# The two point-cloud loops: four engines' steps written out, TensorE's loop kept

## The chip, the cores and the metric

One core of a Trainium2 chip runs the whole program. The metric is the device time of one execution in microseconds (us). Five engines work side by side, each with its own stream of instructions: TensorE (PE in the profile; its weight loads have a row of their own, PEld), VectorE (DVE), ScalarE (ACT), GpSimd (POOL) and SyncE (SP), which only issues DMAs here. They meet at semaphores: an instruction raises one when it is done, another engine waits for a count.

## The reference

The model is a chain of six stages on an activation `x` of 2 x 64 x 1024 numbers: a quantised product, a state-space mixer, a mixture of low-rank experts, a point-cloud stage, a block-sparse linear layer and a gated feed-forward network. Each stage normalises `x` and adds its result to it. Only the fourth is touched. It sorts 1024 points along four space-filling curves, and for each point takes a window of ten neighbours on each curve; a small attention runs over each window, twice (layer 1 and layer 2, with other weights):

```python
scores = jnp.einsum('bihd,bjhd->bhij', qh, qh) / np.float32(np.sqrt(headdim))
attn = jax.nn.softmax(scores, axis=-1)
out = jnp.einsum('bhij,bjhd->bihd', attn, qh).reshape(B * N, k, total)
fused = out @ W_lin.T + b_lin
...
h1 = jnp.einsum('oc,bnkc->bonk', W_conv1, g1)
h1 = _lrelu(_instance_norm(h1, (2, 3)))
feats1 = h1.max(axis=-1)
```

`qh` holds, for a point and its ten neighbours, the differences between neighbour and point. After the attention come a linear map folded with a convolution, statistics over all points, and the maximum over the ten neighbours.

## The kernel before

`build` calls the stages one after the other. `stage_point_cloud` calls `stage_cloud_layer` twice. A layer first sorts its points and then runs its main work in `STEPS` = 43 steps of 24 points; a step is spread over all engines, and the engines work on different steps at once.

What an engine does in a step is a function `step(it, lagged)` in its own part of `stage_cloud_layer`; `lagged(n)` names the step n before. In the order of the data: POOL subtracts each point from its neighbours (`differences`, L2050, three steps ahead; X, of which two of four buffers stand in hT). PE makes the scores (`scores`, L1591 a mask, L1599 64 small products into two PSUM banks) once VectorE has freed those banks. VectorE takes the maximum (`shift`, L1907) and subtracts it (L1909), ScalarE the exponential (L1803), VectorE sums and inverts (`denominators`, L1938, L1940), POOL multiplies (`normalise`, L2068). The result is split into a high half (ScalarE, L1787) and a low half (POOL, L2076; in layer 1 VectorE and ScalarE take a quarter of it, L1919, L1796). Two steps later VectorE turns it (`turn`, L1931), and SyncE places it with four DMAs, a quarter of the partitions each, in the tile PT (`place`, L1528). Four steps later PE multiplies it with the rows (`weighted_rows`, L1619), ScalarE copies the output from PSUM (`unload`, L1779) and issues the DMA that turns X into rows (`turn_rows`, L1810). Five steps later PE does the linear products (`linear`, L1640 and L1648, in layer 2 L1644), and six steps later VectorE takes statistics and the maximum over neighbours (`reduce`, L1889, L1895).

`walk` (L1477) lays the steps out on each engine. Steps 0 to 7 are written out, then a loop of the hardware (`Fori`, L1481) runs 8 rounds of four steps (`PHASES` = 4), and steps 40 to 48 are written out again; the last ones only finish lagged work. POOL writes out steps 0 to 3 and 36 on instead. Within the loop the step number stands in a register: a buffer's place and a semaphore's count that depend on it are worked out by the engine's sequencer. All five engines have such a loop.

```python
with eng.Fori(first // PHASES, (STEPS - last) // PHASES) as four:
    for ph in range(PHASES):
        body(four * PHASES + ph, lambda lag, ph=ph: (four * PHASES + (ph - lag), (ph - lag) % PHASES))
```

Of the kernel before, what the change touches and what calls it, by code (L numbers as in the profile page):

```python
# [1246 lines left out]
STEPS = -(-N // STEP)  # L1247
# [11 lines left out]
PHASES = 4  # L1259
FIRST = 2 * PHASES  # L1260
LAST = 3
# [4 lines left out]
TURN_LAG, PV_LAG, LINEAR_LAG, REDUCE_LAG = 2, 4, 5, 6  # L1266
# [141 lines left out]
def stage_cloud_layer(nc, k, dr, c, layer):  # L1408
    O = C * layer
    nb = 1 if layer == 1 else B  # L1410
    with ExitStack() as ctx:
# [62 lines left out]

        block = ctx.enter_context(nc.Block())

        def walk(eng, body, first=FIRST, last=LAST):  # L1477

            for it in range(first):
                body(it, lambda lag, it=it: (it - lag, (it - lag) % PHASES))  # L1480
            with eng.Fori(first // PHASES, (STEPS - last) // PHASES) as four:  # L1481
                for ph in range(PHASES):
                    body(four * PHASES + ph, lambda lag, ph=ph: (four * PHASES + (ph - lag), (ph - lag) % PHASES))
            for it in range(STEPS - last, STEPS + REDUCE_LAG):
                body(it, lambda lag, it=it: (it - lag, (it - lag) % PHASES))

        inside = lambda it: not isinstance(it, int) or 0 <= it < STEPS
        draining = lambda it: isinstance(it, int) and it >= STEPS - LAST
# [4 lines left out]
        @block.sync  # L1493
        def _(sp):
            if layer == 1:
                sp.wait_ge(n.stat, n.stats(6))
            sp.dma_start(c.rows_kept, src[:, :]).then_inc(c.kept, 16)
            sp.wait_ge(c.kept, 16 * layer)
            for first, count, copied in ((0, SOON, s_soon), (SOON, N - SOON, s_cc)):
                for a in range(2):  # L1500
                    for b in range(B):
                        for r in range(2):
                            at = b * C + (a * 2 + r) * CH
                            sp.dma_start(c.fTr[r * C:(r + 1) * C, a * B + b, first:first + count],
                                         bass.AP(tensor=c.rows_kept.tensor, offset=c.rows_kept.offset + at * N + first,
                                                 ap=[[0, NM], [N, CH], [1, count]])).then_inc(copied, 16)
            if layer == 1:
                sp.dma_start(c.conv_2[:, :], dr["conv3_last"]).then_inc(c.conv3_in, 16)
                for b in range(B):
                    rows = slice(b * C, (b + 1) * C)  # L1510
                    sp.dma_start(c.conv_d[rows, :, rows], dr["conv3_diag"]).then_inc(c.conv3_in, 16)
            if layer == 2:
                sp.wait_ge(s_f16, f160 + 2)
                for to in range(2):
                    for b in range(B):
                        sp.dma_start(c.both[to * C:(to + 1) * C, b, :], c.f16[b * C:(b + 1) * C, :]).then_inc(s_both, 16)

            def place(it, ph):

                if not inside(it):  # L1520
                    return
                u = ph % 2
                sp.wait_ge(s_turned, t0 + it + 1)
                if draining(it):
                    sp.wait_ge(s_PV, t0 + it - 1)
                for q in range(2 if draining(it) else 4):
                    quad = slice(32 * q, 32 * q + 32)
                    sp.dma_start(c.PT[u][quad, q], c.PC[u][quad]).then_inc(s_PT[u], 16)  # L1528

            walk(sp, lambda it, lagged: place(*lagged(0)))  # L1530

        @block.tensor
        def _(pe):
# [117 lines left out]
            def step(it, lagged):  # L1651
# [6 lines left out]
                weighted_rows(*lagged(PV_LAG))  # L1658
                linear(*lagged(LINEAR_LAG))

            walk(pe, step)
            if layer == 2:

                pe.wait_ge(c.conv3_in, 16 * (1 + B))
# [21 lines left out]
        def _(act):  # L1686
# [125 lines left out]
            def step(it, lagged):  # L1812
# [10 lines left out]
                    edges(it)  # L1823
                place_half(*lagged(TURN_LAG))

            walk(act, step)
            for b in range(nb):
                act.wait_ge(s_end, nb)
                sc.activation(c.stdb[:, b:b + 1], c.mvb[:, b, 1:2], ACT.Sqrt, bias=k.eps[:, 0:1]).then_inc(s_std, 1)
# [12 lines left out]
        def _(v):  # L1842
# [119 lines left out]
                        vec.tensor_copy(early[:, 4:5], c.partial[:, b, 0:1]).then_inc(s_part, 1)  # L1962
                        vec.tensor_scalar(early[:, 5:6], c.partial[:, b, 1:2], float(EARLY * COLS), None, ALU.mult).then_inc(s_part, 1)

            walk(v, step)

            v.wait_ge(s_red, t0 + STEPS)
            v.wait_ge(s_part, part0 + 4 * nb)
# [46 lines left out]
        def _(pool):  # L2015
# [67 lines left out]
            first_differences()  # L2083
            for it in range(1, AHEAD):
                differences(it, it)
            walk(pool, step, PHASES, LAST + PHASES)
            if layer == 2:

                pool.wait_ge(k.wt_in, 16)
# [106 lines left out]
```

## Time and profile before

| what | value |
|---|---|
| median of the runs | 991.23 us (991.07 to 992.38) |
| profiled execution | 990.41 us, its span from first to last instruction 988.8 us |
| mean granted TensorE clock | 0.988 of full speed |
| busy, share of the span | PE 923.1 us (93%), DVE 737.8 us (75%), ACT 405.3 us (41%), POOL 441.9 us (45%) |
| instructions in the profile | 36916 |
| steps of layer 1, first scores to last | 501 to 661 us |
| steps of layer 2 | 712 to 889 us |

In the rows of the profile a line begins with the engine or with the line of kernel.py ("L1889"), the operation and the tiles "out<-in". A time in brackets, "[0.36 <-issue]", is how long the engine stood idle just before, and what ended that; "issue" means that no semaphore explains it. Work on registers, waits and branches of a sequencer have no rows. PEclk is the granted clock as a share of full speed.

### The profile page before, as it was taken

Reading aid. Unit: us, or ns where it says so; the run is one execution under the profiler, and the core shown is the slowest. Engines: PE = TensorE matmul, PEld = TensorE weight load, DVE = VectorE, ACT = ScalarE, POOL = GpSimd, SP = SyncE. Lnnn points to the kernel's source line nnn. Section 1 sums busy time; section 2 is a strip of 40 time slices with the busy share of each in tenths; the row PEclk is TensorE's granted clock in tenths of the full one; section 3 lists DMA queues with packets and bytes.
Section 4 is the critical chain, followed back from the end, with each engine's and each line's share of the span. In section 5 each row is a group of like instructions: output and inputs, shape, how many; then the busy total and the mean of one; then the engine's idle time right before and its main releaser. Section 6 shows DMA issues by size and latency. Waiting matters only on the chain. (4 is left out here: it accounts for less than half of the span.)

```text
span 988.8 us, 36916 instructions
## 1 busy us (share of the span) xinstructions
PE 923.1 (93%) x15278; PEld 702.3 (71%) x15279; DVE 737.8 (75%) x1974; ACT 405.3 (41%) x722; POOL 441.9 (45%) x410
## 2 busy tenths in 40 slices
PE   4899899999999999999978988889979999999998
PEld 2799879696969697865975666657955666665695
DVE  7697747956666484887968999997879999997410
ACT  6343414141423333211355666654354555554010
POOL 1101212630212212020099899980499999986000
PEclk9999999999999999999998999999989999999999
DMA  9997787877887796566247666682356555562650
GB/s 365 407 408 286 262 327 270 319 291 281 305 307 301 255 329 250 186 257 256 106 75 132 129 148 138 138 146 67 103 105 126 127 126 124 127 127 51 261 250 22
DMA packets 148961, 204.95 MB, mean 207 GB/s; under 512 B 99409, under 2 KB 101137, under 8 KB 148498
## 3 DMA queue, kind: packets, MB, share of 16 engines
q1 hardware_dynamic: 55058, 172.06, 49.2%
q10 hardware_dynamic: 91392, 23.34, 14.8%
q0 software_dynamic: 2432, 8.42, 2.3%
q8 instruction: 59, 0.97, 0.4%
q14 instruction: 20, 0.16, 0.1%
HBM read 154.45 MB, written 1.61 MB: 158 GB/s over the span
## 5 line engine op out<-in xcount | busy, mean ns | idle before, releaser
L546 PEld LDWEIGHTS ps<-hT,ring 128*128 128x128 f32 x2304 | 258.1, 192 | 6.7 <-issue 5.7
L546 PE MATMUL ps<-hT,ring 128*128 128x128 f32 x2304 | 260.0, 275 | 0.8 <-ACT xc L692 0.8
L1619 PE MATMUL ps<-PT,ring 128*64 128x120 f16 x2752 | 99.3, 224 | 25.7 <-DMA PT<-P_turned 11.2
L1619 PEld LDWEIGHTS ps<-PT,ring 128*64 128x64 f16 x2752 | 86.2, 112 | 35.8 <-issue 25.4
L1787 ACT CAST PP<-S 128x480 f16<-128x480 f32 x86 | 66.8, 777 | 99.2 <-POOL S L2068 97.2
L978 POOL TENSOR_TENSOR y_y<-y_z,sgate 128x512 f32<-128x512 f32 x16 | 20.1, 1273 | 193.0 <-DVE y_z L909 193.0
L579 PE MATMUL ps<-wt,y_n 128*128 128x512 f32 x224 | 99.4, 596 | 1.5 <-DVE xs L901 1.5
L2068 POOL TENSOR_TENSOR S<-S,den 128x480 f32<-128x480 f32 x86 | 85.7, 997 | 21.2 <-DVE den L1940 19.6
L808 DVE SCALAR_TENSOR_TENSOR xc<-xpad,parg,xc 128x128 f32<-128x128 f32 x192 | 59.9, 376 | 43.4 <-ACT xc L692 42.3
L2076 POOL TENSOR_TENSOR PP<-S,PP 128x360 f16<-128x360 f32 (+1 forms) x86 | 86.9, 1010 | 6.5 <-ACT PP L1787 6.5
L1779 ACT COPY OT<-ps 128x960 f32<-128x960 f32 x86 | 81.5, 948 | 11.5 <-PE ps L1619 11.5
L2050 POOL TENSOR_TENSOR X<-sortedT,ring 128x960 f16 (+1 forms) x42 | 79.0, 1881 | 0.0
L1644 PE MATMUL ps<-OT,WN 128*128 128x480 f32 x172 | 77.3, 573 | 0.0
L2050 POOL TENSOR_TENSOR hT<-sortedT,ring 128x960 f16 (+2 forms) x42 | 76.9, 1831 | 0.4 <-ACT sortedT L1711 0.4
L579 PEld LDWEIGHTS ps<-wt,y_n 128*128 128x128 f32 x224 | 41.4, 190 | 48.8 <-issue 48.7
L1803 ACT ACTIVATE S<-S 128x480 f32<-128x480 f32 x86 | 52.0, 604 | 37.8 <-DVE S L1909 36.6
L1907 DVE TENSOR_REDUCE mx<-ps 128x16 f32<-128x480 f32 x86 | 55.9, 650 | 12.2 <-PE ps L1599 10.7
L1931 DVE STREAM_TRANSPOSE P_turned<-PP 128x512 f32<-128x512 f32 x86 | 60.4, 702 | 3.4 <-PE ps L1619 3.4
L1938 DVE TENSOR_REDUCE den<-S 128x16 f32<-128x480 f32 x86 | 56.0, 651 | 8.7 <-ACT S L1803 4.7
L1889 DVE BATCH_NORM_STATS2 stats<-ps 128x240 f32 (+2 forms) x129 | 48.1, 400 | 17.9 <-PE ps L1644 8.1
L1909 DVE TENSOR_TENSOR S<-ps,mx 128x480 f32<-128x480 f32 x86 | 56.5, 658 | 3.0
L834 DVE TENSOR_SCALAR_CACHE_REDUCE junk<-krow,kcol 128x1024 bf16<-128x1024 f32 (+3 forms) x64 | 51.8, 809 | 0.6 <-DVE kcol L824 0.2
(330 smaller groups left out, 1503.1 us busy)
## 6 DMA issues: line engine op xcount, KB each, us to landing
ring<-in_w_in SPq DMA_DIRECT2D x36, 2048.0 KB, 9.5
wt<-in_w_out SPq DMA_DIRECT2D x14, 2048.0 KB, 7.9
PT<-P_turned SPq DMA_DIRECT2D x332, 64.0 KB
ring<-in_w SPq DMA_DIRECT2D x8, 1024.0 KB, 12.6
ctx_chunks<-in_ctx SPq DMA_DIRECT2D x4, 1024.0 KB, 8.7
krow<-keys_scratch POOLq DMA_DIRECT2D x8, 512.0 KB, 7.6
mchunk<-in_mask_t POOLq DMA_DIRECT2D x8, 512.0 KB, 8.8
ring<-in_w_out SPq DMA_DIRECT2D x2, 2048.0 KB, 7.9
```

What stands on the lines that cost most here:

```text
L546: mm = nc.tensor.matmul(ps[:, bank, j * T:(j + 1) * T], weights[:, j, kc * P:(kc + 1) * P], k.hT[:, kc, :], start=kc == 0, stop=kc == KC - 1)
L579: mm = nc.tensor.matmul(ps[:, 6 + c, :], rows[:, j, :], weights[:, j, c * HALF:(c + 1) * HALF], start=j == 0, stop=j == GB - 1)
L808: vec.scalar_tensor_tensor(out=dst, in0=src, scalar=params(j, tap), in1=dst, op0=ALU.mult, op1=ALU.add).then_inc(s_cv, 1)
L1619: mm = nc.tensor.matmul(ps[half, out_bank(it) + slot // 4, at:at + 4 * ROWS], XR[:, slot, half], PT[:, :, r * SLOTS + slot, 0:ROWS, part], ...
L1644: mm = nc.tensor.matmul(H, c.WN[:, a, 0, :], OT[:, a, :, :], start=False, stop=a == 1)
L1779: sc.copy(c.OT[ph % 2][:, :, :, :].rearrange("p a b n -> p a (b n)"), ps[:, out_bank(it):out_bank(it) + 2, 0:2 * COLS]).then_inc(s_O, 1)
L1787: sc.copy(c.PP[ph % 2][:, :, 0:ROWS, 0], c.S[ph % 2][:, :, :]).then_inc(s_hi, 1)
L1909: vec.tensor_tensor(S[:, :, :].rearrange("p (r s) i -> p r s i", r=2), scores, fcopy(c.mx[u][:, :], [[SLOTS, 2], [1, SLOTS], [0, ROWS]]), ...
L1931: vec.transpose(words(c.PC[ph % 2]), words(c.PP[ph % 2])).then_inc(s_turned, 1)
L2050: ins = gp.tensor_tensor(fcopy(c.X[u][:, 0, 0:1], full(cnt)), fcopy(c.fsT[:, 0, bass.ds(it * STEP, 1)], trio(start, cnt, 1)), fcopy(c.fTr[ ...
L2068: gp.tensor_tensor(S, S, fcopy(c.den[ph % 2][:, :], [[1, 2 * SLOTS], [0, ROWS]]), ALU.mult).then_inc(s_P, 1)
L2076: gp.tensor_tensor(PP[:, mine, 0:ROWS, 1], c.S[ph % 2][:, mine, :], PP[:, mine, 0:ROWS, 0], ALU.subtract).then_inc(s_lo, 1)
```

## The change

`walk` now writes out all 43 steps and the lagged ones behind them, and takes no engine. A new `walk_in_loop` keeps the loop as it was, and PE alone calls it. On VectorE, ScalarE, GpSimd and SyncE a step's number is then a plain number everywhere: places and counts are constants in the instructions. The work of each step, its order on each engine and every wait are the same.

```diff
--- before.py
+++ after.py
@@ -1474,15 +1474,18 @@
 
         block = ctx.enter_context(nc.Block())
 
-        def walk(eng, body, first=FIRST, last=LAST):
-
-            for it in range(first):
-                body(it, lambda lag, it=it: (it - lag, (it - lag) % PHASES))
-            with eng.Fori(first // PHASES, (STEPS - last) // PHASES) as four:
+        def walk(body, first=0, end=STEPS + REDUCE_LAG):
+
+            for it in range(first, end):
+                body(it, lambda lag: (it - lag, (it - lag) % PHASES))
+
+        def walk_in_loop(eng, body):
+
+            walk(body, 0, FIRST)
+            with eng.Fori(FIRST // PHASES, (STEPS - LAST) // PHASES) as four:
                 for ph in range(PHASES):
                     body(four * PHASES + ph, lambda lag, ph=ph: (four * PHASES + (ph - lag), (ph - lag) % PHASES))
-            for it in range(STEPS - last, STEPS + REDUCE_LAG):
-                body(it, lambda lag, it=it: (it - lag, (it - lag) % PHASES))
+            walk(body, STEPS - LAST)
 
         inside = lambda it: not isinstance(it, int) or 0 <= it < STEPS
         draining = lambda it: isinstance(it, int) and it >= STEPS - LAST
@@ -1527,7 +1530,7 @@
                     quad = slice(32 * q, 32 * q + 32)
                     sp.dma_start(c.PT[u][quad, q], c.PC[u][quad]).then_inc(s_PT[u], 16)
 
-            walk(sp, lambda it, lagged: place(*lagged(0)))
+            walk(lambda it, lagged: place(*lagged(0)))
 
         @block.tensor
         def _(pe):
@@ -1658,7 +1661,7 @@
                 weighted_rows(*lagged(PV_LAG))
                 linear(*lagged(LINEAR_LAG))
 
-            walk(pe, step)
+            walk_in_loop(pe, step)
             if layer == 2:
 
                 pe.wait_ge(c.conv3_in, 16 * (1 + B))
@@ -1823,7 +1826,7 @@
                     edges(it)
                 place_half(*lagged(TURN_LAG))
 
-            walk(act, step)
+            walk(step)
             for b in range(nb):
                 act.wait_ge(s_end, nb)
                 sc.activation(c.stdb[:, b:b + 1], c.mvb[:, b, 1:2], ACT.Sqrt, bias=k.eps[:, 0:1]).then_inc(s_std, 1)
@@ -1962,7 +1965,7 @@
                         vec.tensor_copy(early[:, 4:5], c.partial[:, b, 0:1]).then_inc(s_part, 1)
                         vec.tensor_scalar(early[:, 5:6], c.partial[:, b, 1:2], float(EARLY * COLS), None, ALU.mult).then_inc(s_part, 1)
 
-            walk(v, step)
+            walk(step)
 
             v.wait_ge(s_red, t0 + STEPS)
             v.wait_ge(s_part, part0 + 4 * nb)
@@ -2083,7 +2086,7 @@
             first_differences()
             for it in range(1, AHEAD):
                 differences(it, it)
-            walk(pool, step, PHASES, LAST + PHASES)
+            walk(step)
             if layer == 2:
 
                 pool.wait_ge(k.wt_in, 16)
```

## Rows read from the trace of the kernel before

**Rows 1.** Busy us by stretch, PE PEld DVE ACT POOL, clock, DMA, GB/s.

```profile
500.00:551.00 51.00, 41.38 (x1447) 30.86 (x1445) 39.04 (x84) 28.90 (x60) 46.25 (x39) 0.93 0.70 112
568.70:583.55 14.85, 13.15 (x436) 9.28 (x436) 14.15 (x34) 9.70 (x16) 14.60 (x12) 1.00 0.65 141
767.76:784.49 16.73, 16.31 (x438) 10.06 (x427) 15.88 (x33) 8.92 (x12) 15.68 (x12) 1.00 0.59 125
```

**Rows 2.** Timeline of DVE in layer 1: start us, duration us, instruction.

```profile
572.93 0.65 DVE L1907 TENSOR_REDUCE mx<-ps 128x16 f32<-128x480 f32 x1
...
576.57 0.65 DVE L1907 TENSOR_REDUCE mx<-ps 128x16 f32<-128x480 f32 x1
...
579.88 0.42 DVE L1889 BATCH_NORM_STATS2 stats<-ps 128x240 f32 x1 [0.21 <-issue]
...
580.52 0.65 DVE L1907 TENSOR_REDUCE mx<-ps 128x16 f32<-128x480 f32 x1
```

**Rows 3.** Timeline of POOL in layer 1.

```profile
579.61 1.01 POOL L2068 TENSOR_TENSOR S<-S,den 128x480 f32<-128x480 f32 x1
...
583.55 1.00 POOL L2068 TENSOR_TENSOR S<-S,den 128x480 f32<-128x480 f32 x1 [0.25 <-DVE den L1940]
```

**Rows 4.** PE by line, 568.6 to 642.8 us: busy, mean ns, idle.

```profile
L1619 PE MATMUL ps<-PT,ring 128*64 128x120 f16 x640 | 22.6, 221 | 8.3 <-ACT OT L1779 8.3
```

**Rows 5.** Waits of DVE over the whole kernel: us in total, times, longest.

```profile
DVE stats L1889 <- issue: 4.0, 14, 0.4
```

**Rows 6.** Timeline of DVE in layer 2, in the loop and after it.

```profile
780.26 0.73 DVE L1889 BATCH_NORM_STATS2 stats<-ps 128x240 f32 x2 [0.36 <-issue]
...
881.48 0.65 DVE L1907 TENSOR_REDUCE mx<-ps 128x16 f32<-128x480 f32 x1
...
885.48 0.65 DVE L1907 TENSOR_REDUCE mx<-ps 128x16 f32<-128x480 f32 x1
```

**Rows 7.** Timeline of PE in layer 2, in the loop and after it.

```profile
771.48 0.75 PE L1599 MATMUL ps<-hT 64*32 64x30 f16 x64
...
775.73 0.65 PE L1599 MATMUL ps<-hT 64*32 64x30 f16 x64
776.48 1.14 PE L1619 MATMUL ps<-PT,ring 128*64 128x120 f16 x32
...
779.88 0.65 PE L1599 MATMUL ps<-X 64*32 64x30 f16 x64
...
880.33 0.65 PE L1599 MATMUL ps<-X 64*32 64x30 f16 x64
880.91 1.16 PE L1619 MATMUL ps<-PT,ring 128*64 128x120 f16 x32
```

**Rows 8.** Instruction queues, 500 to 551, then 653 to 675 us.

```profile
q8 instruction: 11, 0.18, 1.5%
q14 instruction: 3, 0.02, 0.2%
...
q8 instruction: 4, 0.07, 1.3%
```

**Rows 9.** DMA queues, whole span: packets, MB, share of 16 engines.

```profile
q14 instruction: 20, 0.16, 0.1%
```

**Rows 10.** DMA queues from 551 to 653 us, all of them.

```profile
q10 hardware_dynamic: 28592, 7.09, 39.9%
q1 hardware_dynamic: 5362, 7.32, 26.3%
```

**Rows 11.** Timeline of PE in layer 1, the eleventh step.

```profile
542.04 1.81 PE L1619 MATMUL ps<-PT,ring 128*64 128x120 f16 x32 [1.92 <-DMA PT<-P_turned]
```

**Rows 12.** Waits of PE, 500 to 551, 712 to 762, 653 to 675 us.

```profile
PE ps L1619 <- DMA PT<-P_turned: 4.6, 4, 1.9
...
PE ps L1619 <- DMA PT<-P_turned: 2.1, 2, 1.2
...
PE ps L1619 <- DMA PT<-P_turned: 3.3, 4, 1.4
```

## The prediction

> **What bounds the kernel now.** The chain of waits doesn't help here: it reaches back only to 921 us, long after the two loops that are changed. So I read the loops round by round, in the table of busy times. A round is four steps. In layer 1 it takes 14.85 us, in layer 2 16.73 us [rows 1]; the five rounds of layer 1 and three of layer 2 that I read agree to within 0.02 us, so one of each stands there. The granted clock is 1.00 in both, the 2.4 GHz level, so the clock is not in question.
>
> Layer 1 is set by VectorE (DVE). Its instructions stand end to end: from one maximum (L1907) to the next is 3.64 us, but 3.95 us in the step in which the loop goes back to its top [rows 2]. There the statistics (L1889) start after 0.21 us of idle time that no semaphore explains ("issue"), where in the other steps they overlap the instruction before; the whole loss is 3.95 - 3.64 = 0.31 us. GpSimd (POOL) is as full, 14.60 us of 14.85 [rows 1], and its only pause, in the step of 3.94 us, is a wait for VectorE's denominators [rows 3]. TensorE (PE) has room: in twenty steps it waits 8.3 us for ScalarE's output copy, 0.4 us a step [rows 4]. So 0.31 us a round is lost on the engine that sets the pace, and POOL would follow if it went.
>
> That this idle time belongs to the loop and to nothing else is seen in the list of waits over the whole kernel: "issue" holds VectorE up 14 times [rows 5]. Eight rounds have seven ways back to the top; two layers make 14. Straight-line code, the rest of the kernel, never starved VectorE.
>
> Layer 2 has two engines at the limit. VectorE takes 16.73 us a round inside the loop, with 0.36 us of idle at the way back, but 4.00 us a step in the steps written out after the loop [rows 6]. PE is end to end as well, and names no wait there. Its step in the loop is 4.15 us from one start of the scores (L1599) to the next, of which 0.75 us lie between the scores' start and that of the weighted rows (L1619); in the steps written out those are 0.58 us apart [rows 7]. The 0.17 us are PE's own work on registers, and PE keeps its loop. One step in four takes 4.25 us, its scores 0.75 us instead of 0.65 us.
>
> **The change part by part.**
>
> *VectorE, layer 1.* The way back to the top goes: 7 x 0.31 = 2.2 us, on the path in every round, since nothing else idles for it. Next in line is POOL, as full as VectorE without the loop, so nothing beyond the 0.31 us is to be had. The other register work of the loop (indices, waits against registers) I cost at nothing: it runs beside VectorE's previous instruction, as the 3.64 us steps inside the loop show.
>
> *VectorE, layer 2.* Alone it would go from 16.73 to 4 x 4.00 = 16.00 us, 5.1 us in seven rounds. That is the upper bound, and PE cuts it off: four of its steps take 4 x 4.15 = 16.60 us. What is left is 0.13 us a round, or 0.03 us if the long step of 4.25 us stays. I take 0.12 us, 7 x 0.12 = 0.8 us: the scores are slow once a round now, as I read it because VectorE is late in freeing the banks that they write, and after the loop, where VectorE has made up for its pause, they take 0.65 us [rows 7]. What is late next: VectorE would wait some 0.15 us a step for PE's linear products (L1644).
>
> *POOL, ScalarE, SyncE.* Their ways back lie under waits: POOL's under its own subtraction, which runs on meanwhile; ScalarE, busy 9.70 us of the round [rows 1], and SyncE wait for others in every step. They issue the same DMAs in the same order, so no queue is passed by anything. Nothing, then; were the cover gone, each would cost about what VectorE's way back does.
>
> *What is added: code.* A round has 34 instructions with a row on VectorE, 16 on ScalarE, 12 on POOL [rows 1], and 20 DMA issues (16 on SyncE, 4 on ScalarE): 82. Seven more copies in two layers are 1,148, perhaps half as many again with the waits that stand by themselves. In the 51 us at the start of layer 1 PE ran 1,447 matmuls and 1,445 weight loads [rows 1] and fetched 11 blocks of 16 KB [rows 8], 62 bytes an instruction; the other engines fetch 8 KB at a time (20 blocks, 0.16 MB) [rows 9]. So 9 to 13 more of these come, an estimate, within stretches that have no instruction packet now: from 551 to 653 us only the two data queues show [rows 10].
>
> Such a block goes through the same DMA engines as the quarters of the turned tile, and PE waits for the last quarter: 1.92 us at 542.04 us [rows 11], among PE's first fetches of its loop. The price from both sides: in the first 50 us of each layer 14 blocks (11 and 3 in both layers, layer 1 stands for them) go with 4.6 and with 2.1 us of PE's waits for the tile, 6.7 / 28 = 0.24 us each; at the end of layer 1, four blocks with 3.3 us, 0.83 us each, though the draining steps have waits of their own [rows 8, 12]. The lower bound is nothing, not a gain: a fetch takes nothing off. A block half as large should cost half of 0.24 us, 0.12 us, or 1.6 us for 13; in layer 1, where PE has 0.4 us a step to spare [rows 4], delays of that size are covered, so I take 0.2 us, near the lower end. With the cover gone it is 13 x 0.24 = 3.1 us.
>
> *Weighed against the skill.* VectorE's way back costs 0.31 us by the rows. The Trainium skill (Advanced Engine Details and Errata, Control Flow Timing) puts a compare-and-branch at about 108 ns; by that figure 14 of them are an estimated 1.5 us, and the time would be 989.7 us. The measured 0.31 us decides. The Trainium skill (Runtime: NRT & Kernel Launch, Instruction fetch mechanics) also has the next block of straight-line code fetched while the one before runs, mostly hidden; by that rule the code term is nothing and the time 988.2 us. The trace agrees for VectorE itself [rows 5], not for the tiles that share the DMA engines [rows 11].
>
> **The sum.** 2.2 + 0.8 - 0.2 = 2.8 us less. The profiled execution took 990.41 us (988.8 us of span and 1.6 us around it), 0.82 us under the median of the runs. It would come to 987.6 us, and the median of 991.23 us to 988.4 us, 0.28% less.
>
> **The rivals.**
>
> *Layer 2 gives nothing.* PE's long step may be its own and not VectorE's doing. Then layer 2 gives 0.03 us a round, 0.2 us, and the time is 991.23 - 2.2 - 0.2 + 0.2 = 989.0 us. For it: PE names no wait there. Against it: the long scores come once a round, as VectorE's pause does.
>
> *Instruction blocks hold up the turned tile: slower.* Place: PE's wait before L1619, in stretches that have no fetch now. At 0.24 us a block the gain of 3.0 us is eaten (991.3 us); from 0.39 us a block it is slower by over 0.2%; half-way between 0.24 and 0.83 us (0.54 us, 7.0 us for 13) it is 995.2 us. For it: 1.92 us at one blow, and no reserve on VectorE and POOL in layer 1. Against it: blocks half as large, and PE's 0.4 us a step.
>
> *The stalls at the start of the layers go too.* Fetches come at other times, and a quarter of the tile may miss its collision: up to 1.9 us in layer 1 and 1.2 us in layer 2, the longest waits there [rows 12]; 985.3 us. Against it: those blocks are mostly PE's, which stay.
>
> *Only the branch goes.* The change does less than it says: part of the 0.31 us stays, as waits that now stand by themselves or pauses at VectorE's own blocks. With half of it left, 1.1 us in layer 1 and nothing in layer 2: 990.1 us. Against it: no such pause outside the loop [rows 5].
>
> **How the numbers follow.** A measurement of this kernel tells about 0.2% from no change, 2.0 us: faster is below 989.25 us, slower above 993.2 us. Chances: the forecast 0.50 (by itself 987.6 to 989.3 us), layer 2 nothing 0.17, stalls go too 0.11, only the branch 0.10, blocks 0.12. Faster: nearly all of the forecast (0.47), the better part of layer 2 nothing (0.10) and the stalls (0.11), 0.68. Slower: the dearer half of the blocks, 0.07. The same: 0.25. For 8 in 10 the range takes the forecast, layer 2 and the branch whole, the stalls down to 986.2 us and the cheap blocks up to 991.2 us.
>
> **What would show it.** Right: VectorE's "issue" before L1889 gone; a round of 14.54 us in layer 1 without POOL's pause; in layer 2 a round of 16.6 us, VectorE waiting for L1644 in most steps, PE's scores 0.65 us in every step; 29 to 33 blocks of 8 KB in place of 20. Wrong: rounds of 16.7 us in layer 2 (first rival); new waits of PE for the turned tile between 555 and 650 or 765 and 880 us (second); no wait of PE near 542 us (third); "issue" left on VectorE (fourth). A gain over 5 us would mean that PE doesn't bound layer 2, and that I have read its loop wrongly.

## The result and the profile after

| | before | after |
|---|---|---|
| median, 12 runs each | 990.46 us (986.49 to 992.38) | 986.26 us (982.29 to 990.87) |
| ratio, 95% interval | | 0.9967 (0.9951 to 0.9982) |
| the same pair a second time (12 runs after, 26 before) | 990.38 us | 989.99 us, ratio 0.9988 (0.9970 to 1.0007) |
| profiled execution, its span | 990.41, 988.8 us | 986.18, 984.5 us |

By the ratio of the first measurement the change saves 3.3 us, by that of the second 1.2 us, and the second interval includes no change at all; the two overlap between 1.8 and 3.0 us. (The recorded ratio is not the quotient of two medians: by the medians it would be 4.2 and 0.4 us.) Single runs of one kernel lie up to 9 us apart, so the time alone can't carry the argument. The traces can. Lines below L1480 have moved by 3 (L1889 is now L1892, L1619 is L1622).

First, where the time went. Both executions are cut at the same places: the start of the mask product of steps 0, 12 and 40 of each layer. The rows are busy times by stretch; the first number behind the stretch is its length, then PE, PEld, DVE, ACT, POOL, the granted clock, DMA. Before:

```profile
0.00:501.15 501.15, 477.45 (x4380) 387.82 (x4382) 357.34 (x1117) 170.79 (x334) 96.80 (x134) 0.99 0.77 285
501.15:549.24 48.09, 38.81 (x1325) 28.64 (x1326) 37.55 (x79) 28.05 (x59) 43.88 (x35) 0.93 0.70 113
549.24:652.77 103.53, 92.40 (x3055) 65.25 (x3054) 98.67 (x224) 67.43 (x112) 101.16 (x84) 1.00 0.67 142
652.77:712.10 59.33, 53.84 (x1410) 46.68 (x1409) 48.24 (x154) 27.08 (x55) 18.76 (x23) 1.00 0.45 100
712.10:762.90 50.80, 43.22 (x1290) 29.84 (x1290) 39.61 (x76) 27.17 (x48) 46.29 (x35) 0.93 0.60 108
762.90:880.12 117.22, 114.45 (x2913) 70.55 (x2912) 111.24 (x225) 62.48 (x85) 109.66 (x85) 1.00 0.59 125
```

After:

```profile
0.00:498.62 498.62, 475.32 (x4380) 385.18 (x4382) 358.13 (x1117) 170.80 (x333) 96.49 (x134) 1.00 0.77 286
498.62:549.50 50.88, 39.44 (x1328) 29.30 (x1326) 37.75 (x81) 29.04 (x59) 44.54 (x36) 0.88 0.66 111
549.50:650.89 101.39, 92.62 (x3054) 65.45 (x3053) 97.47 (x221) 66.89 (x111) 100.02 (x83) 0.99 0.67 143
650.89:710.68 59.79, 53.70 (x1410) 46.35 (x1409) 48.21 (x154) 27.31 (x55) 19.04 (x23) 1.00 0.39 97
710.68:758.11 47.43, 41.16 (x1292) 28.64 (x1292) 39.61 (x76) 26.93 (x48) 46.37 (x35) 1.00 0.63 119
758.11:874.82 116.71, 114.97 (x2914) 70.61 (x2914) 112.90 (x225) 62.70 (x84) 109.75 (x84) 1.00 0.60 126
```

Only the two steady stretches, steps 12 to 39, are quiet enough to read, and they too are safe only where no stall of the start reaches into them: 103.53 - 101.39 = 2.14 us in layer 1, 117.22 - 116.71 = 0.51 us in layer 2, 2.65 us together. The other 1.7 us of the 4.3 us of span is what is left of larger differences of both signs: 2.5 us less before layer 1 even starts, where no instruction has changed, 2.8 us more in its first twelve steps, 3.4 us less in the first twelve of layer 2, 0.5 us more at the end of layer 1 and 1.0 us after step 40 of layer 2. Reading "layer 1 got slower, layer 2 faster" from this pair would be wrong.

VectorE in layer 1 (start us, duration us, instruction), beside [rows 2]; the gap that stood ahead of the statistics is closed, and maxima follow each other by 3.63 to 3.64 us in every step:

```profile
572.66 0.65 DVE L1910 TENSOR_REDUCE mx<-ps 128x16 f32<-128x480 f32 x1
...
576.30 0.65 DVE L1910 TENSOR_REDUCE mx<-ps 128x16 f32<-128x480 f32 x1
...
579.31 0.40 DVE L1892 BATCH_NORM_STATS2 stats<-ps 128x6 f32<-128x240 f32 x1
...
579.93 0.65 DVE L1910 TENSOR_REDUCE mx<-ps 128x16 f32<-128x480 f32 x1
```

One round of each layer, beside [rows 1]:

```profile
568.44:582.97 14.53, 13.17 (x436) 9.30 (x436) 14.03 (x34) 9.71 (x16) 14.53 (x13) 1.00 0.67 144
770.78:787.44 16.66, 16.37 (x418) 10.11 (x416) 16.10 (x33) 8.94 (x12) 15.68 (x13) 1.00 0.60 127
```

14.85 us have become 14.53 us, with POOL busy for all of it; 16.73 us have become 16.66 us (16.64 to 16.71 over the seven rounds of steps 12 to 39). "issue" ahead of VectorE's statistics [rows 5] is gone from its waits. TensorE and VectorE in layer 2, beside [rows 7]:

```profile
770.80 0.65 PE L1602 MATMUL ps<-hT 64*32 64x30 f16 x64
771.55 1.14 PE L1622 MATMUL ps<-PT,ring 128*64 128x120 f16 x32
...
774.95 0.65 PE L1602 MATMUL ps<-X 64*32 64x30 f16 x64
775.74 1.14 PE L1622 MATMUL ps<-PT,ring 128*64 128x120 f16 x32
...
779.14 0.78 PE L1602 MATMUL ps<-X 64*32 64x30 f16 x64
779.91 1.13 PE L1622 MATMUL ps<-PT,ring 128*64 128x120 f16 x32
...
783.30 0.74 PE L1602 MATMUL ps<-hT 64*32 64x30 f16 x64
```

```profile
774.60 0.25 DVE L1943 RECIPROCAL den<-den 128x16 f32<-128x16 f32 x1
774.85 0.73 DVE L1892 BATCH_NORM_STATS2 stats<-ps 128x6 f32<-128x240 f32 x2
```

TensorE steps by 4.15 to 4.19 us here (one step of the stretch takes 4.23 us), and from scores to weighted rows it still takes 0.75 to 0.79 us: its loop now sets the pace. Scores of 0.78 us no longer make a long step: the one at 779.14 us takes 4.16 us, the one before it, with scores of 0.65 us but 0.79 us to the weighted rows, 4.19 us. VectorE starts its statistics 0.25 us after the reciprocal, where it takes 0.17 us in the version whose TensorE is written out too (798.76 to 798.93 us there). I read this as the wait for L1647, too short to be named.

Code: the page has 30 packets of 8 KB where there were 20 [rows 9]. In the steady stretches, 551 to 653 us and 762 to 870 us, there are now five each:

```profile
q14 instruction: 30, 0.25, 0.1%
...
q14 instruction: 5, 0.04, 0.1%
...
q14 instruction: 5, 0.04, 0.2%
```

TensorE's waits for the turned tile from 500 to 551, 712 to 762 and 653 to 675 us, beside [rows 12]: longer at the start of layer 1, shorter at that of layer 2, the same at the end of layer 1.

```profile
PE ps L1622 <- DMA PT<-P_turned: 7.6, 4, 3.7
...
PE ps L1622 <- DMA PT<-P_turned: 1.3, 1, 1.3
...
PE ps L1622 <- DMA PT<-P_turned: 3.3, 3, 1.8
```

### The profile page after: what moved, and what is told of

Same layout as the page of the kernel before. It is cut to its first block and busy times, and to the rows that moved or that the text cites. A ratio compares the mean times of both kernels' runs of the same rounds, so it can differ in the third digit from the quotient of the medians.

```text
span 984.5 us, 36036 instructions
## 1 busy us (share of the span) xinstructions
PE 920.2 (93%) x15278; PEld 699.1 (71%) x15279; DVE 739.0 (75%) x1974; ACT 405.9 (41%) x722; POOL 441.4 (45%) x410
## 5 line engine op out<-in xcount | busy, mean ns | idle before, releaser
L1622 PE MATMUL ps<-PT,ring 128*64 128x120 f16 x2752 | 99.1, 224 | 25.3 <-DMA PT<-P_turned 14.9
L1622 PEld LDWEIGHTS ps<-PT,ring 128*64 128x64 f16 x2752 | 86.1, 112 | 36.1 <-issue 20.6
L2053 POOL TENSOR_TENSOR X<-sortedT,ring 128x960 f16<-128x960 f32 x42 | 79.3, 1888 | 0.0
L2053 POOL TENSOR_TENSOR hT<-sortedT,ring 128x960 f16<-128x960 f32 (+1 forms) x42 | 77.2, 1837 | 0.0
L1647 PE MATMUL ps<-OT,WN 128*128 128x480 f32 x172 | 76.3, 566 | 0.0
L1892 DVE BATCH_NORM_STATS2 stats<-ps 128x6 f32<-128x240 f32 (+1 forms) x129 | 48.1, 401 | 13.7 <-PE ps L1647 6.8
```

The lines of the kernel that those rows point to most:

```text
L1622: mm = nc.tensor.matmul(ps[half, out_bank(it) + slot // 4, at:at + 4 * ROWS], XR[:, slot, half], PT[:, :, r * SLOTS + slot, 0:ROWS, part], ...
L1647: mm = nc.tensor.matmul(H, c.WN[:, a, 0, :], OT[:, a, :, :], start=False, stop=a == 1)
L2053: ins = gp.tensor_tensor(fcopy(c.X[u][:, 0, 0:1], full(cnt)), fcopy(c.fsT[:, 0, bass.ds(it * STEP, 1)], trio(start, cnt, 1)), fcopy(c.fTr[ ...
```

## The experiments

**VectorE alone.** From the kernel before; `written`, whose definition is left out here and below, lays out steps 0 to 48 one after the other, and the other four engines keep `walk`.

```diff
-            walk(v, step)
+            written(step)
```

> Only VectorE's steps are written out; ScalarE, GpSimd, SyncE and TensorE keep their loops. Theory (VectorE's way back to the top is all that the change removes): the same gain as the whole change, about 2.8 us (ratio 0.997); in the steady part of layer 1 every step of 3.63 us, a round of 14.54 us; in layer 2 a round of 16.65 us, as after the change; 'issue' gone from the list of VectorE's waits. First rival (the other engines' ways back count as well, one behind the other): a step of about 3.9 us stays once a round in layer 1, now ended by GpSimd or ScalarE, and the time stays within 1 us of the kernel before. Second rival (the added code costs something on the other three queues): the gain is over 3.5 us, because their code is as short as before.

986.82 us, ratio 0.9969 (0.9949 to 0.9988): the whole gain, 2.49 + 0.32 us in the steady stretches. "issue" is gone from VectorE's waits, and a round of layer 1 is:

```profile
568.76:583.28 14.52, 13.19 (x444) 9.32 (x440) 14.03 (x33) 9.69 (x16) 14.52 (x13) 1.00 0.67 144
```

Layer 2 has rounds of 16.64 to 16.77 us. The change's other three engines were written out for nothing.

**All but VectorE.** ScalarE, GpSimd and SyncE written out, VectorE and TensorE in loops; the cut shows ScalarE, the edit is the same for the other two.

```diff
-            walk(act, step)
+            written(step)
```

> ScalarE, GpSimd and SyncE written out; VectorE and TensorE keep their loops. Theory: nothing gained, since these ways back lie under waits: rounds of 14.85 and 16.73 us, VectorE's 'issue' 14 times and 4 us, time within 1 us of the kernel before (ratio 0.999 to 1.001). First rival (their ways back count): a step of 3.95 us gets shorter, the round in layer 1 under 14.75 us. Second rival (blocks of code hold up the turned tile): the time rises by 1 to 2 us, with new waits of TensorE for that tile in the stretches that had no fetch.

988.77 us, ratio 0.9990 (0.9970 to 1.0010). In the steady stretches it is 0.10 us under the kernel before in layer 1 and 0.24 us over it in layer 2, with six of the ten added blocks of code. The round and the "issue" are those of before, so the theory holds:

```profile
568.17:583.02 14.85, 13.34 (x436) 9.41 (x436) 14.15 (x34) 9.69 (x16) 14.60 (x12) 1.00 0.66 141
...
DVE stats L1894 <- issue: 4.0, 14, 0.4
```

**VectorE's loop by eight steps.** Is it the way back, or the registers of every step?

```diff
+            with eng.Fori(FIRST // 8, (STEPS - LAST) // 8) as eight:
+                for ph in range(8):
+                    body(eight * 8 + ph, lambda lag, ph=ph: (eight * 8 + (ph - lag), (ph - lag) % PHASES))
...
-            walk(v, step)
+            walk_by_eight(v, step)
```

> The kernel before with one change: VectorE's loop runs four rounds of eight steps, so it goes back to its top 3 times a layer in place of 7. Theory (the way back itself costs the 0.31 us, not the work on registers that every step of the loop does): steps of 3.95 us in layer 1 only once in eight steps, 'issue' 6 times on VectorE in place of 14; in layer 2 the same 3 of 7; 4/7 of the gain of the whole change, 1.7 us (ratio 0.998). Rival (register work of the loop gathers up and is paid once in four steps wherever the loop turns): the steps of 3.95 us stay once in four, time as before.

987.86 us beside 988.31 us, ratio 0.9992 (0.9978 to 1.0007). Right for layer 1: steps of 3.95 us at 15, 23 and 31 alone, rounds of 14.52 and 14.84 us in turn, 1.30 us less over steps 12 to 39 (4/7 of 2.2 us are 1.25), and 6 times "issue":

```profile
DVE stats L1899 <- issue: 1.8, 6, 0.4
```

Wrong for layer 2: steps 12 to 39 took 117.10 us, as before (117.22). Fewer ways back buy nothing there, because TensorE's 4.15 us a step come right behind.

**TensorE written out in layer 2.** In the changed kernel.

```diff
-            walk_in_loop(pe, step)
+            if layer == 1:
+                walk_in_loop(pe, step)
+            else:
+                walk(step)
```

> The changed kernel with TensorE written out as well, in layer 2 alone. Theory (TensorE's register work between scores and weighted rows, 0.15 us a step, sets layer 2 once VectorE's pause is gone): steps 8 to 39 of layer 2 take 4.00 us in place of 4.16, a round 16.0 us, which is 32 x 0.16 = 5.1 us less than the changed kernel; some 23 more blocks of 16 KB for TensorE (28 steps x 216 instructions x 62 bytes) are covered by the 1.3 us by which the turned tile lands early in layer 2: about 981 us (ratio 0.991). First rival (TensorE's matmuls, not the registers, take 4.15 us): rounds stay at 16.6 us, the time at 986 us. Second rival (the blocks hold up the turned tile, 0.24 us each): 23 x 0.24 = 5.5 us given back, waits of TensorE for the tile between 755 and 880 us, the time at 986 us or above.

981.25 us, ratio 0.9905 (0.9877 to 0.9934). The scores are followed by the weighted rows 0.61 us later, and the step is 4.00 to 4.01 us:

```profile
798.95 0.65 PE L1602 MATMUL ps<-X 64*32 64x30 f16 x64
799.56 1.14 PE L1622 MATMUL ps<-PT,ring 128*64 128x120 f16 x32
...
802.96 0.65 PE L1602 MATMUL ps<-hT 64*32 64x30 f16 x64
```

So the 0.17 us of register work did set layer 2. Steps 12 to 39 took 113.94 us, 2.8 us under the changed kernel and 1.9 us over 28 x 4.00: 22 more blocks of 16 KB cost 0.09 us each, 1.5 us of it in three waits for the turned tile. Steps 8 to 11, 16.03 us in place of 16.63, give 0.6 us more. That is 3.4 us found in the trace, where the medians differ by 5.0 us; the rest isn't accounted for. The forecast of 5.1 us had taken the blocks as covered.

**TensorE written out in layer 1**, the price of code where it buys nothing.

```diff
-            walk_in_loop(pe, step)
+            if layer == 2:
+                walk_in_loop(pe, step)
+            else:
+                walk(step)
```

> The changed kernel with TensorE written out as well, in layer 1 alone. TensorE does not set layer 1's pace, so this shows the price of code by itself: some 23 more blocks of 16 KB in the stretch from 550 to 650 us. Theory (TensorE's 0.34 us of reserve a step and the half us by which the tile lands early cover most of a block): within 1.5 us of the changed kernel, about 986 us (ratio 0.996), steps of 3.63 us but for a few. Rival (0.24 us a block, as at the start of the layers): 23 x 0.24 = 5.5 us more, 992 us, TensorE's waits for the turned tile in many steps from 550 to 650 us, with VectorE and GpSimd waiting behind it.

993.36 us, ratio 1.0032 (1.0007 to 1.0057): the rival. Steps 12 to 39 take 106.65 us, 5.3 us more, with 22 more blocks of 16 KB between 551 and 653 us: 0.24 us a block, what [rows 12] gave for the start of the layers. TensorE's waits from 565 to 645 us, in total, times, longest:

```profile
PE ps L1622 <- DMA PT<-P_turned: 7.3, 12, 2.1
PE ps L1602 <- issue: 2.9, 5, 0.9
```

Both kinds are new in these steps. Blocks hold up the tile: eleven of the twelve waits end 0.9 to 1.9 us after a block of 16 KB has been moved. And TensorE runs dry in the middle of its scores, after 41 of 64 products, with nothing but code to wait for; all five pauses of this kind end 1.3 to 1.5 us after such a block:

```profile
630.94 0.46 PE L1602 MATMUL ps<-hT 64*32 64x30 f16 x41
632.33 0.27 PE L1602 MATMUL ps<-hT 64*32 64x30 f16 x23 [0.93 <-issue]
```

**VectorE written out, TensorE in layer 2 alone, the other three in loops.**

```diff
-            walk(v, step)
+            written(step)
...
-            walk(pe, step)
+            if layer == 1:
+                walk(pe, step)
+            else:
+                written(step)
```

> VectorE written out in both layers, TensorE in layer 2 alone; ScalarE, GpSimd and SyncE keep their loops. Theory (only these two engines set the pace): the time of the changed kernel with TensorE's layer 2 written out, 981.25 us, within 1.5 us; steps of 3.63 us in layer 1 and of 4.00 us in layer 2. Rival (with TensorE at 4.00 us a step nothing has room left, and the other engines' ways back come to the path in layer 2): a step in four longer than 4.00 us, 0.1 to 0.3 us a round, up to 2 us more, ended by GpSimd, ScalarE or the turned tile.

982.46 us beside 988.31 us, ratio 0.9928 (0.9907 to 0.9950): within the interval of the version with all four written out and TensorE in layer 2, with seven blocks less of code. Layer 1 steps by 3.63 us. In layer 2 a step takes 4.00 us where no tile is late, but steps 12 to 39 take 114.61 us, 0.67 us more than there. So the theory holds: the ways back of the other three engines do not come to the path.

**TensorE written out in layer 2, VectorE in its loop.** The edit of TensorE's walk above, alone.

> The kernel before with TensorE written out in layer 2 alone; VectorE and the other three keep their loops. Theory (VectorE's pause of 0.36 us a round adds to whatever the engines need otherwise): a round of layer 2 of 4 x 4.00 + 0.36 = 16.36 us in place of 16.73, 7 x 0.37 = 2.6 us less, and some 1.5 us of it given back to TensorE's blocks as in the run with all written out: about 989 us, layer 1 as before with 14.85 us. So the two loops are worth more together (9 us) than VectorE's alone (3 us) and TensorE's alone (1 to 3 us). Rival (TensorE's loop alone sets layer 2, VectorE's pause is absorbed once it has room): a round of 16.0 us, 5 us less, 985 us.

986.59 us beside 988.31 us, ratio 0.9994 (0.9980 to 1.0008). Neither case: where no tile is late a round takes 16.69 us, not 16.36 or 16.0 us:

```profile
774.60:791.29 16.69, 14.43 (x382) 8.63 (x380) 15.84 (x33) 8.88 (x12) 15.66 (x13) 1.00 0.80 125
...
786.00 0.65 DVE L1915 TENSOR_REDUCE mx<-ps 128x16 f32<-128x480 f32 x1
...
790.52 0.65 DVE L1915 TENSOR_REDUCE mx<-ps 128x16 f32<-128x480 f32 x1
...
DVE stats L1897 <- issue: 2.2, 6, 0.4
```

In the loop VectorE's maxima come 4.03, 4.03, 4.52 and 4.12 us apart, and 4.00 us in the version before this one, which differs by VectorE's loop alone: the loop costs it 0.69 us a round, not the 0.36 us of named idle time. So before the change two engines sat within 0.1 us of the same limit, VectorE with 16.69 us a round and TensorE with 4 x 4.15 = 16.60 us. Lifting one gives 0.04 to 0.09 us a round, lifting both 0.7 us. Here TensorE's blocks take back more than that: over steps 12 to 39 layer 2 takes 118.57 us, 1.35 us more than before, with waits of up to 2.5 us for the tile, where the kernel before has none. Layer 1, whose loops are those of before, takes 104.88 us in place of 103.53, because the stall of its start came in step 12 here: a difference between steady stretches has to be checked for that.

**More code on SyncE.** To price blocks of 8 KB, 64 waits for a semaphore that is already there, behind SyncE's DMAs of each step of the changed kernel.

```diff
+                for _ in range(64):
+                    sp.wait_ge(s_turned, t0 + it + 1)
```

> The changed kernel with 64 more waits, all for a semaphore that is already there, behind SyncE's DMAs in every step: code that does nothing, some 64 x 86 x 62 bytes = 0.34 MB, about 42 more blocks of 8 KB, spread over both layers. It prices the code that the change added (10 blocks). Theory (a block of 8 KB is covered by TensorE's reserve of 0.34 us a step): some 0.02 us a block, under 1 us in all: 986 to 987 us. Rival (an 8 KB block costs half of the 0.31 us that a 16 KB block cost with TensorE written out in layer 1): 42 x 0.15 = 6.5 us more, 992.5 us; the change would then have paid 1.5 us for its code. A third case (SyncE gets through the waits too slowly and issues the tile's DMAs late) would show as SyncE's issue of the turned tile later behind VectorE's turn in every step.

1036.17 us, ratio 1.0490 (1.0475 to 1.0505): the third case, and no price of code. The trace has 31 instructions of waiting behind each step's DMAs, not 64; they start 0.06 us apart, 1.9 us in all. With 2.5 us for the four DMA issues SyncE needs 4.4 us a step, more than the 3.63 us of layer 1. (So only 21 more blocks of 8 KB came, not 42.) SyncE issues the tile's first DMA mostly 0.5 to 3 us after VectorE's turn in place of 0.03 us. TensorE waited 53.9 us for the tile.

**The changed kernel once more**, unaltered.

> The changed kernel once more, unaltered, on the chip of the next two, so that they can be set against it, and for a second profile of it. Theory (the gain lies in the steps after the twelfth of each layer, which are the same in every execution; the first twelve steps of a layer, where TensorE fetches its code, take 45 to 51 us and scatter): ratio to the kernel before 0.997 again; every step of layer 1 from 13 to 39 at 3.63 us and rounds of 16.65 us in layer 2 to within 0.03 us; the first twelve steps different from the first profile by 1 us or more in at least one layer. Rival (what the first profile shows at the start of the layers, 2.8 us longer in layer 1 and 3.4 us shorter in layer 2 than before, is the change's doing): the same differences again.

989.99 us, ratio 0.9988 (0.9970 to 1.0007), not the 0.997 of the theory. The same six stretches, of which four:

```profile
499.09:549.00 49.91, 39.50 (x1325) 29.50 (x1325) 37.73 (x81) 28.52 (x58) 44.01 (x36) 0.90 0.67 112
549.00:650.05 101.05, 92.45 (x3054) 65.31 (x3054) 97.50 (x221) 66.76 (x111) 100.42 (x83) 1.00 0.67 144
650.05:711.87 61.82, 54.93 (x1410) 47.26 (x1409) 48.30 (x154) 27.34 (x55) 19.05 (x23) 0.97 0.40 96
...
762.84:879.48 116.64, 115.28 (x2915) 70.71 (x2914) 112.94 (x225) 62.65 (x84) 109.66 (x84) 1.00 0.60 127
```

The gain of the steady stretches repeats: 2.48 + 0.58 = 3.06 us less than before, steps of 3.63 us from 14 to 39, rounds of 16.64 to 16.73 us. In the starts layer 2's 3.4 us are gone (50.97 us, not 47.43), while layer 1 is again longer than before, by 1.8 us. New is the end of layer 1, 61.82 us, for which the theory had no place: TensorE's wait at step 41 is 2.73 us, 0.76 us before (first line):

```profile
658.12 1.15 PE L1619 MATMUL ps<-PT,ring 128*64 128x120 f16 x32 [0.76 <-DMA PT<-P_turned]
...
657.41 1.62 PE L1622 MATMUL ps<-PT,ring 128*64 128x120 f16 x32 [2.73 <-DMA PT<-P_turned]
```

**TensorE written out in layer 2, once more**, beside the run above.

> The version with TensorE written out in layer 2 alone once more, which had only 7 runs. Theory: 5 us under the changed kernel on the same chip, 9 us (ratio 0.991 to 0.992) under the kernel before; rounds of 16.0 us in layer 2 but for one to three with a wait for the turned tile. Rival (the first measurement was helped by the start of the layers): less than 3 us under the changed kernel.

983.01 us, ratio 0.9933 (0.9906 to 0.9960): under the changed kernel by 5.4 us by the ratios, 7 us by the medians, and under the kernel before by 6.6 us, less than the 9 us of the theory; steps 12 to 39 of layer 2 take 114.2 us. It beats both kernels.

**All five written out.**

```diff
-            walk_in_loop(pe, step)
+            walk(step)
```

> All five engines written out in both layers, the change carried to its end. Theory (layer 2 gains 5 us because TensorE's register work set it, layer 1 loses 7 us because its steps are set by VectorE and the blocks come on top, and the two add): 988 us, 2 us above the changed kernel and 7 us above the version with layer 2 alone; steps of 3.8 us in layer 1, of 4.05 us in layer 2. Rival (TensorE's code already fetched in a written-out layer 1 shortens the start of layer 1, as in the run with layer 1 alone, and layer 2 gains as well): 983 us or less.

988.78 us, ratio 0.9989 (0.9963 to 1.0014). A loss in layer 1 and a gain in layer 2, as the theory had it: against the first profile of the changed kernel steps 12 to 39 take 108.83 us in layer 1 (7.4 us more, where the same code alone cost 5.3) and 114.28 us in layer 2 (2.4 us less).

**Added blocks moved.** The wait at step 41 again: 1.9 to 3.0 us in three of four profiles of kernels with all four engines written out and TensorE's layer 1 in its loop, 0.7 to 0.9 us in six profiles with fewer written out. In the former two added blocks come beside TensorE's first block behind its loop, 650.6 us in the changed kernel once more: VectorE's at 650.2 and another engine's at 653.5 us. The first profile of that kernel has them at the same places (650.8, 651.5 and 654.1 us) and waits 0.70 us.

```diff
+            if layer == 1:
+                for _ in range(30):
+                    v.wait_ge(s_ord, ord0 + 1)
             walk(step)
```

> The version with TensorE written out in layer 2 alone, and 30 waits for a semaphore that is already there on VectorE ahead of layer 1's first step, where it stands idle for 3 us. Layer 1 is that of the changed kernel. The 30 instructions push VectorE's code on by three steps, so that its third added block comes at about 639 us in place of 650 us, ten microseconds ahead of TensorE's first block behind its loop (650.6 us). Theory (two added blocks beside TensorE's own, at 650.2, 650.6 and 653.5 us, hold up the turned tile of step 41: a wait of 1.9 to 3.0 us in three of four profiles of kernels with all four engines written out, 0.6 to 0.9 us in the six others with TensorE's loop in layer 1): the wait at step 41 is 0.9 us or less, steps 40 to 42 take 7.6 to 7.9 us in place of 10.3 to 11.3, and the time is 1 to 2.5 us under that of the same version without the waits (981.25 and 983.01 us): ratio about 0.990. Rival (the other engines' block at 653.5 us with TensorE's alone does it, or chance): a wait of 2 to 3 us at step 41 again, ratio 0.991 to 0.993.

984.78 us, ratio 0.9945 (0.9921 to 0.9969). The 30 waits are 14 instructions in the trace, so VectorE's block moved less than meant, to 647.4 us, but still 7.9 us ahead of TensorE's; the wait stayed:

```profile
661.82 1.81 PE L1622 MATMUL ps<-PT,ring 128*64 128x120 f16 x32 [2.65 <-DMA PT<-P_turned]
```

So VectorE's block isn't needed for it. The other engine's block remains, still between TensorE's first two; but the run without VectorE's had it too (655.5 us) and waited 0.75 us. Whose it is and what it takes beside it stays open.

## Why the prediction was right, and where it was off

The time came to 986.26 us where 988.4 us was forecast, just inside the range, which goes down to 986.2 us. Part of that distance is scatter: the forecast started from a median of three runs, 991.23 us, and twelve runs gave 990.46 us; the same pair a second time gave 1.2 us of gain. What speaks for the forecast is the steady stretches, not the median.

*VectorE, layer 1: 2.2 us.* Right in mechanism and size: the seven long steps are gone, a round takes 14.53 us (14.54 foretold), POOL is full beside it. VectorE alone gives all of it, and with three ways back in place of seven three long steps are left. The rival "only the branch goes" is out.

*VectorE, layer 2: 0.8 us.* Right that TensorE cuts the gain off, which the version with TensorE written out shows. A little too large: the rounds fell to 16.64 to 16.73 us, not 16.60, 0.5 to 0.6 us over 28 steps. Two readings behind the term were off. The step of 4.25 us did go, but not to 4.15 us in every step: in 10 to 11 of the 28 steps the weighted rows start 0.78 us or more after the scores, in place of 0.75 to 0.77, and the step is then 4.17 to 4.23 us. And the length of the scores was the wrong sign to look for: more than half of the steps of the changed kernel have scores of 0.74 us or more, most of them in steps of 4.15 to 4.16 us. The first rival (0.2 us) has a share in what is missing; what holds the weighted rows back by 0.03 us in those steps no run told. The way back was also too small a reading of VectorE's loop: 0.69 us a round, 0.36 us of it named.

*POOL, ScalarE, SyncE at nothing.* Right for time on their engines: writing out these three alone moves no round.

*Code at 0.2 us.* Ten blocks, 9 to 13 foretold. In the steady stretch of layer 1 they cost nothing: TensorE waits 0.56 to 0.61 us in place of 0.33 us in a step or two, and VectorE's steps stay at 3.63 us. At the end of layer 1 the term was too small: in four of five profiles with all four engines written out and TensorE's layer 1 in its loop step 41 waits 1.9 to 3.0 us, in place of 0.8 us. So the second rival was half right, in a stretch to which the forecast gave no thought, where TensorE leaves its loop and fetches as well. In an execution that meets it some 2 of the 2.8 us are given back (the end of layer 1 took 61.82 us in place of 59.33), which would fit the second measurement (1.2 us). That it is the added code is argued from which kernels show it, not shown: one profile of the changed kernel has the same blocks and not the wait.

*The stalls at the start of the layers.* The third rival did not come: the waits of 3.7 and 2.5 us in layer 1 were longer, if anything. The first twelve steps took 45.2 to 49.5 us in four profiles with VectorE in a loop, 47.6 to 51.5 us in seven with it written out and TensorE's layer 1 in its loop; too few to call it the change's or to rule it out.

*The sum.* 2.8 us forecast; 2.65 and 3.06 us in the steady stretches of two profiles; 3.3 and 1.2 us by the ratios of the two measurements, with single runs that lie up to 9 us apart. That the first comes within half a us of the forecast is in part luck.

*The skill's rules.* VectorE's way back costs 0.31 us by the rows. The figure of about 108 ns for a compare-and-branch (the Trainium skill, Advanced Engine Details and Errata, Control Flow Timing) would make an estimated step of 3.64 + 0.11 = 3.75 us; the trace has 3.95 us wherever the loop turns, at three places where it turns three times. The trace has the branch itself, though the rows shown here leave it out: on VectorE 0.29 to 0.33 us pass from the start of its compare-and-branch to the start of the sequencer's next instruction, in all 14 ways back. That the next block of straight-line code is fetched ahead and mostly hidden (the Trainium skill, Runtime: NRT & Kernel Launch, Instruction fetch mechanics) agrees with VectorE, which shows no "issue" once written out, and not with TensorE written out in layer 1, which shows 2.9 us of it.

## What to carry to other kernels

Take each engine's loop by itself: writing out pays on the engine that sets the pace, costs code everywhere else, and where two engines sit at the same limit only both together pay. Before writing an engine out, count its bytes a step: in the steady stretches ten 8 KB blocks were hidden, while 22 blocks of 16 KB cost 5.3 us where TensorE had 0.34 us a step to spare (7.4 us with layer 2 written out too) and 1.9 us where the tile had landed 1.3 to 2.0 us early. Compare two traces by stretches that repeat; a difference in one that doesn't repeat needs a second profile before it is a cause.

## What the runs showed of the hardware

A long wait of TensorE cost more than itself. After 3.69 us at 519.73 us in the changed kernel the granted clock was 0.51, the 1.2 GHz level, up to the next step:

```profile
515.18:519.73 4.55, 0.86 (x66) 0.57 (x66) 2.85 (x6) 3.02 (x7) 4.55 (x4) 0.70 0.94 193
519.73:523.92 4.19, 4.19 (x43) 2.64 (x43) 1.66 (x4) 1.17 (x2) 1.72 (x3) 0.51 0.34 67
523.92:530.72 6.80, 6.68 (x221) 4.70 (x220) 6.22 (x14) 3.89 (x7) 5.74 (x5) 1.00 0.56 124
```

The weighted rows took 1.81 us in place of 1.14, and the step 8.74 us: 3.69 us of waiting, 5.05 us of products that take some 3.3 us at full clock. A wait of 2.49 us was followed by 4.25 us at 0.50, one of 2.06 us, in the run with TensorE's layer 1 written out, by weighted rows of 1.16 us, at full clock. The length of the one wait doesn't decide it: in the kernel before the clock was 0.54 over the 7.27 us from 729.73 us, behind four pauses of 0.5 to 1.4 us within 8 us. So the prediction's 1.9 us for the stall at [rows 11] was too little: that step took 6.53 us, 2.9 us more than 3.63. Such stalls at the start of the layers may well be most of the scatter from run to run; no run took them away.

An instruction that waits for a semaphore that is already there takes SyncE 0.06 us, so a few dozen of them in a step are a cost of their own.

A way back costs other engines less than VectorE. From the start of the compare-and-branch to that of the sequencer's next instruction ScalarE and GpSimd took 0.25 to 0.31 us in layer 1 and 0.16 to 0.18 us in layer 2, SyncE 0.16 to 0.18 us in both.
